# Relative-value sums stored token by token instead of head by head, in a transformer block on one core

## The edit

The tensor of each `WT` is declared with the token before the head, and a view with the indices in the old order is used everywhere. Head h of token s of a partition lies at word 6 s + h, where it lay at word 256 h + s. All instructions, their number, shapes and waits stay; only the addresses within a partition change. The writes of one head, adjacent words before, step by 24 bytes. The reads of the relative value products get the six heads of a token in adjacent words. For a row of the grid the five tokens of a strip are adjacent too (runs of 30 words); for a column of the grid the tokens are 5 tokens (120 bytes) apart (runs of 6 words).

```diff
+def by_head(t):
+
+    return t[:].rearrange("p s r -> p r s")
...
-        WT = [sb(f"WT{f}", [3 * REL, HALF, S], F32R) for f in range(2)]
+        WT = [by_head(sb(f"WT{f}", [3 * REL, S, HALF], F32R)) for f in range(2)]
```

## What the kernel has to compute

```python
attn = einsum('bhqd,bhkd->bhqk', q, k) * scale
attn = attn + einsum('bhqd,qkd->bhqk', q, tab_kv[iv] + tab_kh[ih]) * scale
attn = softmax(attn, axis=-1)
out = einsum('bhqk,bhkd->bhqd', attn, v)
out = out + einsum('bhqk,qkd->bhqd', attn, tab_vv[iv] + tab_vh[ih])
```

## The kernel as it stood

| what | value |
|---|---|
| time, median of 3 | 529.8 us (528.55 to 529.96) |
| the profiled execution: its time, its span | 530.75 us, 528.8 us |
| TensorE busy | 493.6 us (93%) |
| VectorE busy | 368.9 us (70%) |
| ScalarE busy | 341.3 us (65%) |
| relative value products, L1050 (528 matmuls) | 24.5 us (90 columns), 29.9 us (102 columns), 2.9 us (6 columns) |
| ScalarE writes `WT`, L692 (96 times, 64x256) | 36.7 us, 382 ns each |
| VectorE writes the low part of `WT`, L175 (96 times, 32x256) | 40.5 us, 422 ns each |

### Its profile

One profiled execution on the slowest core, in us unless ns is written; L12 is line 12 of the kernel. 1 busy time (PEld: TensorE's weight loads), 2 busy tenths in 40 slices (PEclk: granted clock), 3 DMA queues, 4 the chain that ended last, 5 costly groups with the idle time before them and its releaser, 6 DMA issues.

```text
span 528.8 us, 11868 instructions
## 1 busy us (share of the span) xinstructions
PE 493.6 (93%) x4448; PEld 465.3 (88%) x4448; DVE 368.9 (70%) x956; ACT 341.3 (65%) x926; POOL 186.8 (35%) x177
## 2 busy tenths in 40 slices
PE   5986898999999999999999999999999888799997
PEld 4985797999999999999999999999988777799996
DVE  5456648877887888788868887878688798732220
ACT  3536687777677858775876678677866767444431
POOL 3816533731643163226313531453236452000000
PEclk9997999999999999999999999999999899799999
DMA  8743021004001200220021002100212100000000
GB/s 219 122 78 97 1 33 30 2 1 61 1 2 16 47 1 2 31 31 2 2 32 30 2 2 33 30 1 2 34 29 68 39 2 1 1 16 16 31 30 30
DMA packets 14163, 15.98 MB, mean 30 GB/s; under 512 B 7582, under 2 KB 11877, under 8 KB 13893
## 3 DMA queue, kind: packets, MB, share of 16 engines
q1 hardware_dynamic: 13842, 14.80, 14.3%
q10 hardware_dynamic: 264, 0.43, 0.3%
HBM read 7.36 MB, written 2.36 MB: 18 GB/s over the span
## 4 chain that ended last, share of the span: by engine, by line
PE 77%; DVE 11%; ACT 4%; issue 3%; POOL 2%; DMA 2%; ACTq 1%; SPq 0%; DVEq 0%; POOLq 0%
PE bank L1001 20%; PE bank L1056 11%; PE bank L1030 8%; PE bank L1020 7%; PE bank L1186 6%; PE bank L1127 6%; PE bank L1050 5%; PE bank L1043 4%; PE bank L1045 3%; PE bank L1044 3%; DVE OT L642 3%; DVE negmax L840 2%; DVE PT_lo L175 2%; ACT P L676 2%; PE bank L976 2%
## 5 line engine op out<-in xcount | busy, mean ns | idle before, releaser
L516 POOL TENSOR_TENSOR P<-P,rden 128x512 f32<-128x512 f32 x96 | 98.9, 1042 | 227.7 <-DVE rden L845 227.7
L676 ACT ACTIVATE P<-bank,negmax 128x256 f32<-128x256 f32 x192 | 89.3, 471 | 11.4 <-DVE negmax L840 10.2
L685 ACT ACTIVATE PT_hi<-bank 128x512 fp32r<-128x512 f32 x96 | 57.5, 599 | 57.3 <-PE bank L1030 57.1
L642 DVE TENSOR_TENSOR OT<-bank,OT 64x225 f32<-64x225 f32 (+2 forms) x224 | 84.7, 378 | 5.4 <-PE bank L1050 0.6
L1030 PE MATMUL bank<-ident,P 128*128 128x128 f32 x384 | 61.8, 284 | 12.2 <-DVE PT_lo L175 9.8
L175 DVE TENSOR_TENSOR PT_lo<-bank,PT_hi 128x512 fp32r<-128x512 f32 x96 | 65.4, 681 | 10.7 <-ACT PT_hi L685 10.3
L840 DVE TENSOR_REDUCE negmax<-bank 128x2 f32<-128x512 f32 x96 | 61.6, 683 | 16.0 <-PE bank L1020 15.9
L1043 PE MATMUL bank<-PT_hi,V_hi 128*128 128x256 f32 x192 | 61.6, 321 | 2.1 <-ACT OT L694 0.7
L1030 PEld LDWEIGHTS bank<-ident,P 128*128 128x128 f32 x384 | 41.9, 142 | 23.0 <-issue 11.1
L1056 PE MATMUL bank<-q_hi,key_hi 128*34 128x90 f32 (+3 forms) x272 | 60.3, 249 | 0.6 <-DVE k_lo L601 0.6
L1056 PE MATMUL bank<-q_lo,key_hi 128*34 128x90 f32 (+3 forms) x272 | 60.8, 250 | 0.0
(11 more groups left out here) (110 smaller groups left out, 1243.4 us busy)
## 6 DMA issues: line engine op xcount, KB each, us to landing
rel_whole<-rel_stage SPq DMA_DIRECT2D x32, 96.0 KB, 3.4
rel_whole<-rel_stage SPq DMA_DIRECT2D x28, 90.0 KB, 2.9
out<-OT SPq DMA_DIRECT2D x8, 192.0 KB, 2.0
raw_sb<-in_qkw SPq DMA_DIRECT2D x3, 384.0 KB, 8.3
raw_sb<-in_qkw SPq DMA_DIRECT2D x6, 192.0 KB, 8.2
val_raw<-in_val_rel SPq DMA_DIRECT2D x3, 264.0 KB, 5.7
pw_sb<-in_proj_w SPq DMA_DIRECT2D x1, 576.0 KB, 4.9
rel_whole<-in_w SPq DMA_DIRECT2D x1, 576.0 KB, 4.3
```

The source lines that it names most:

```text
L516: pool.tensor_tensor(P[h % 3][:], P[h % 3][:], rden[:, h % 4, :].unsqueeze(2).to_broadcast([128, TC, S]), ALU.mult).then_inc(probs_scaled, 1)
L642: ins = eng.tensor_tensor(dst, src, dst, ALU.add)
L676: ins = act.activation(P[h % 3][:, t, :], score_bank[h % 2][:, t * S:t * S + S], ACT.Exp, bias=negmax[:, h % 4, t:t + 1], accum_out=den[:, ...
```

## Expected

The prediction took the head loop as bound by TensorE, which also waits for the writers once per pair of heads. It summed 529.8 + 17 (writers) - 13 (shorter products) to 533.8, rounded to 533 us, range 517 to 545.

## On the chip

Slower: a run takes 3.9% more time than it did.

The changed kernel takes 550.29 us (549.65 to 551.66) against 529.88 us for the kernel before in the same measurement: a ratio of 1.039, 95% interval 1.0359 to 1.0421. Slower was forecast, at a chance of 0.50, but by 3 us and not by 20: 533 us with a range of 517 to 545.

A forecast was written before the change was run, and what follows sets the result against it.

The forecast's parts named there:

- the writers slow down, and that outweighs the saving: Head loop: ScalarE and VectorE write sums at 24-byte steps, +17 us, against 13 us saved on TensorE; slower had chance 0.50.
- half of what a hop to a non-adjacent word costs TensorE: Writes of the sums: at half TensorE's hop cost, each writer grows by some 0.2 to 0.25 us, 96 times.
- a net of 4 us between two terms of 17 and 13: Whole kernel: 17 us added by the delayed value products, less 13 us of saved TensorE time.
- what their growth costs: Tight half of the heads, 48: two writers in a row delay the next value products by about 0.35 us, +17 us.
- 13 us of shorter products on the path: Relative value products: of 14 us saved on TensorE, 13 count, the wait for the writers swallowing the rest.
- 14 us for the shorter products: Relative value products reading adjacent columns: 20.5 us at most, 14 counted after weight loads and issue between products.
- rounding 533.8 down: Last step of the forecast: 529.8 + 17 - 13 is 533.8 us, rounded down to 533.
- The product of 6 columns: Relative value products: 183 ns, taken with 281 ns for 256 adjacent columns to give 0.39 ns a column.
- 20.5: Relative value products: upper limit of the saving in us, 240 x 57 ns + 272 x 25 ns.
- TensorE's cost of a hop: Relative value products before the change: reading one element per hop costs about 1.7 to 2.4 times the adjacent rate.
- the loop bound by TensorE: Head loop: TensorE busy 49.60 of 50 us, yet waiting for the other two engines once in every pair of heads.

## Review

### Why the prediction was right in direction and wrong in size

**The main cause.** Writing 24 bytes apart made ScalarE's copy of a head's sums 264 ns longer (382 to 646) and VectorE's low part 203 ns longer (422 to 625), 96 times each. Both stand in a row between the value products of one head and the release of the only PSUM bank that the next head's can use. With the stepped writes alone and the reads as before the kernel took 551.3 us, 21.5 more than before. In the changed kernel TensorE's idle time ahead of the value products rose from 2.1 to 18.9 us. That it is the writers' time, and not the addresses as such, was shown by adding instructions of 266 and 199 ns to the two writers, ahead of the release and with all words adjacent: 555.7 us, 26.5 more. (That is 5.0 us more than the stepped writes cost, for nearly the same added time; the low part also ended 0.09 us later than there.)

**Where it is paid.** The value products of an odd head and those of the even head behind it are 3.09 us apart on the mean before the change and 3.51 after it. These 47 short gaps grew by 20.0 us in all; the 48 long ones, from an even head to an odd one, lost 0.7. In a short gap ScalarE first does its exponentials, then copies the sums, then VectorE writes the low part, and the value products follow. With the stepped writes alone the low part ended 0.47 us later, the growth of both writers in full, and the gap grew by 0.40.

**Moving the time off the release helps by half.** With the same extra instructions put behind the release the kernel took 541.2 us, 12.0 more than before instead of 26.5. The two engines work in order, so what stands behind the release of one head stands ahead of the next head's: the copy of the sums still started 0.21 us later, and the short gaps took 7.9 of the 9.0 us by which the span grew in the profiled executions. Two value banks are no measure of what the gate costs. In a kernel with two value banks and three side banks, in place of one and four, the layout by token cost 21.9 us (577.1 against 555.2), with 0.2 us of idle time left at the value products; it was paid in waits for the side tiles and the transposes, and up to 9.5 us of it, by an estimate from the mean granted clocks of 0.943 and 0.958, may be TensorE's clock. What a second value bank with all four side banks would do was not run.

**TensorE's clock is not the cause.** Its mean granted clock was 0.984 before, 0.977 in the changed kernel and 0.981 with the extra instructions ahead. If TensorE had been the limit all the time, the difference would make (1 - 0.977) x 547.9 - (1 - 0.984) x 528.8 = 4.1 us of the 20, and 2.0 us of the 26.5; both are estimates and upper bounds.

**Right: the writers slow down, and that outweighs the saving.** The prediction took half of what a hop to a non-adjacent word costs TensorE and came to 0.2 to 0.25 us for each writer; 0.264 and 0.203 were measured. That is (646 - 382) / 256 = 1.03 ns more for an element on ScalarE and 0.79 ns on VectorE. The Trainium skill (Vector Engine (DVE) Microarchitecture Reference, section 5.2, Measured stream behaviour on trn2) says that VectorE's port runs at full rate only on runs of two or more adjacent 4-byte words that start on an 8-byte boundary, and that the penalties of reads and writes add only in part. This case agrees: 422 ns with all adjacent, 606 with the read stepped and the write adjacent, 625 with both stepped; the write stepped alone was not run. ScalarE's 646 ns are this case's own measurement. The direction itself proves little: it rested on a net of 4 us between two terms of 17 and 13.

**Mis-sized a little: what their growth costs.** The prediction took 0.35 us for each of 48 heads, 17 us. The stepped writes alone measured 21.5 us, and the 47 short gaps grew by 0.40 us each with them.

**The step that failed: 13 us of shorter products on the path.** The prediction counted 14 us for the shorter products, saw that the wait for the writers would swallow part of them, and still took 13. With the products reading in the new order and the writes as before the kernel took 528.5 us: 1.3 us were saved. Two things went into that. First, the 14 us are a sum of durations, and durations of consecutive products overlap. By durations the products did lose 240 x 45 + 272 x 9 ns = 13.2 us; but products of 102 columns start 93 ns apart before and 59 ns after, those of 90 columns 62 and 52, which makes an estimated 10.9 us. Second, and far larger, of these only what lies in a long gap, which TensorE's own work fills, comes through: two such gaps in a batch, 0.14 us each. Four of a batch's six tiles of column products lie in short gaps, where the value products cannot start before the writers are done; one that holds two tiles stayed at 2.82 us. The sum with the measured terms is 529.8 + 21.5 - 1.3 = 550.0 us, and 550.3 was measured. Of the 17.3 us between the forecast and the result, 11.7 are this term, 4.5 are the cost of the writers, 0.8 came by rounding 533.8 down, and 0.3 stay over.

Two of the prediction's figures were also off. The product of 6 columns, taken as adjacent, reads words 1 KiB apart before the change; in the changed kernel, where they are adjacent, it took 196 ns, not 183. From 196 ns on, a column costs 0.34 ns, and the most that could be saved is about 16 us by durations and not 20.5; the prediction counted 14 of them. And TensorE's cost of a hop by the prediction's own numbers is 1.8 to 2.5 times its adjacent rate, not 1.7 to 2.4.

**The sign that was there before.** TensorE was busy 49.60 of 50 us in the window from 240 to 290 us of the kernel before, and the prediction called the loop bound by TensorE. That figure counts a matmul from its start to its modelled end, about 280 ns, though such matmuls start 120 ns apart; it can hide a wait of up to 160 ns at every place. So it could not show that the short gaps were already held by the writers and not by TensorE's own work. The timeline could: before the change the value products at the end of all 47 short gaps started within 0.5 us of the low part's end, 28 of them within 0.15 us (40 in the changed kernel).

**Open.** How the 21.5 us split between ScalarE's and VectorE's growth was not measured. What moving time off the release gives back (26.5 against 12.0 us) was measured on added instructions and not on the stepped writes themselves. Both writers were loaded together in every run, and the waits ahead of the transposes, 3.1 us longer in the changed kernel, were not taken apart from the wait for the bank.

### What to carry to other kernels

A layout that suits the reader is paid for by its writers: price the writes first when they stand, one after the other, between a product and the release of its only buffer. Work saved on the engine that seems full counts only in stretches that its own work fills; look in the timeline, stretch by stretch, at what released the next instruction, and not at its busy share. And on an in-order engine what stands behind one release stands ahead of the next, so moving time off the release may win back only a part: here 14.5 of 26.5 us.

### What the runs showed of the hardware that was not expected

- **A stepped read costs VectorE about what a stepped read and write cost together:** 606 against 625 ns, and 422 with neither, for 32x256 of 4-byte words 24 bytes apart.
- **VectorE with two SBUF operands runs long beside GpSimd.** An addition of 112 columns took 270 to 273 ns in the 47 cases with GpSimd idle and 766 to 1110 ns in 46 of the 49 with GpSimd at work. With one SBUF operand a maximum over 48 columns took 198 to 202 ns in all 96 cases. The Trainium skill (GPSIMD Engine Reference, section 1, Specifications) says that GpSimd shares its SBUF interfaces with VectorE and contends with VectorE instructions that have two SBUF inputs; these durations agree with it. An instruction added as a measure needs its own duration read back before the run is judged.
- **Runs of adjacent words did not bring TensorE's products down to their column count.** With 64 weight columns, products of 90 columns (runs of 30 words) start 52 ns apart and those of 102 columns (runs of 6 words) 59 ns apart, at a granted clock of 1.00. At the 0.39 ns a column that the prediction worked out from the durations of 6 and 256 columns they would need 35 and 40.
